# Cross-attention preparation moved into the channel-mix block, and all scaling of probabilities on GpSimd

**Profiler page.** One profiled execution on the slowest core, in us unless ns is written; L12 is line 12 of the kernel. 1 busy time (PEld: TensorE's weight loads), 2 busy tenths in 40 slices (PEclk: granted clock), 3 DMA queues, 4 the chain that ended last, 5 costly groups with the idle time before them and its releaser, 6 DMA issues. The chain is left out here.

```text
span 2204.5 us, 28077 instructions
## 1 busy us (share of the span) xinstructions
PE 2025.7 (92%) x9072; PEld 1613.7 (73%) x9072; DVE 1503.4 (68%) x2325; ACT 1184.5 (54%) x2617; POOL 140.1 (6%) x73
## 2 busy tenths in 40 slices
PE   5999999989999986999999999999957999999986
PEld 4777777768777765877878778787745777777764
DVE  7989888979889884554545545455434777767775
ACT  7667677767867664322222222222138677676661
POOL 0000000000000000010010100101010011111101
PEclk9999999999999998999999999999977999999998
DMA  4143424243343455332513325142240122120111
GB/s 154 67 163 115 153 96 181 100 168 112 136 153 125 162 201 184 123 104 69 172 48 124 100 72 171 40 133 96 76 157 15 34 63 62 62 61 30 62 32 45
DMA packets 116940, 232.67 MB, mean 106 GB/s; under 512 B 12731, under 2 KB 13499, under 8 KB 113765
## 3 DMA queue, kind: packets, MB, share of 16 engines
q1 hardware_dynamic: 102229, 197.85, 26.5%
q10 hardware_dynamic: 14608, 33.58, 3.9%
HBM read 180.73 MB, written 50.66 MB: 105 GB/s over the span
## 5 line engine op out<-in xcount | busy, mean ns | idle before, releaser
L1144 ACT ACTIVATE b_relu<-b_wide 128x512 f32<-128x512 f32 x128 | 76.5, 598 | 524.5 <-PE b_wide L83 524.5
L1228 DVE TENSOR_TENSOR b_sq<-b_relu 128x512 f32<-128x512 f32 x128 | 88.5, 692 | 250.4 <-ACT b_relu L1144 250.3
L81 PE MATMUL a_joint<-a_wt_hi 128*128 128x512 f32 x512 | 207.8, 406 | 24.7 <-issue 14.9
L81 PE MATMUL b_wide<-b_in_hi,w_hi 128*128 128x512 f32 x512 | 204.4, 399 | 20.6 <-POOL b_in_lo L1173 17.0
L82 PE MATMUL b_wide<-b_in_lo,w_hi 128*128 128x512 f32 x512 | 202.4, 395 | 0.0
L82 PE MATMUL b_back<-b_wv_lo,b_sq_hi 128*128 128x512 f32 x512 | 202.2, 395 | 0.0
L83 PE MATMUL b_back<-b_wv_hi,b_sq_lo 128*128 128x512 f32 x512 | 202.2, 395 | 0.0
L81 PE MATMUL b_back<-b_wv_hi,b_sq_hi 128*128 128x512 f32 x512 | 201.9, 394 | 0.0
L83 PE MATMUL b_wide<-b_in_hi,w_lo 128*128 128x512 f32 x512 | 201.9, 394 | 0.0
L83 PE MATMUL a_joint<-a_wt_hi,a_wt_lo 128*128 128x512 f32 x512 | 201.6, 394 | 0.0
L82 PE MATMUL a_joint<-a_wt_lo,a_wt_hi 128*128 128x512 f32 x512 | 201.3, 393 | 0.0
(11 more groups left out here) (196 smaller groups left out, 4821.3 us busy)
## 6 DMA issues: line engine op xcount, KB each, us to landing
a_wt<-w_dram SPq DMA_DIRECT2D x128, 512.0 KB, 3.2
b_w<-w_dram SPq DMA_DIRECT2D x128, 256.0 KB, 2.8
b_h<-h_scratch SPq DMA_DIRECT2D x9, 1024.0 KB, 5.5
a_x<-x_dram SPq DMA_DIRECT2D x8, 1024.0 KB, 5.2
h_scratch<-a_h ACTq DMA_DIRECT2D x8, 1024.0 KB, 4.5
x_scratch<-a_x ACTq DMA_DIRECT2D x8, 1024.0 KB, 6.2
wc_scratch<-a_k ACTq DMA_DIRECT2D x32, 256.0 KB, 2.0
rc_scratch<-a_going ACTq DMA_DIRECT2D x32, 256.0 KB, 2.0
```

What stands on the lines that cost most here:

```text
L81: nc.tensor.matmul(out, s_hi, m_hi, start=start, stop=False)
L1144: nc.scalar.activation(relu[:, o % 2], wide[o % 2][:], ACT.Relu).then_inc(relu_done.sem, 1)
L1228: nc.vector.tensor_tensor(sq[:, o % 2], relu[:, o % 2], relu[:, o % 2], ALU.mult).then_inc(sq_done.sem, 1)
```

**Old kernel.**

| | before |
|---|---|
| median of three runs (lowest, highest) | 2206.57 us (2205.67, 2207.56) |
| profiled execution | 2206.29 us |
| its span | 2204.5 us |
| PE busy | 2025.7 us, 92% |
| DVE busy | 1503.4 us, 68% |
| ACT busy | 1184.5 us, 54% |
| POOL busy | 140.1 us, 6% |
| mean granted TensorE clock | 0.972 |

**Task.**

```python
x = layernorm(x + rwkv(x))                 # time mix, then channel mix: x + rc * (relu(h @ Wk_c.T)**2 @ Wv_c.T)
q, k, v = x @ Wq.T + bq, ctx @ Wk.T + bk, ctx @ Wv.T + bv      # split in 16 heads
attn = softmax(einsum('bhnd,bhmd->bhnm', q, k), axis=-1)       # 2048 queries x 77 keys, each head
x = layernorm(x + einsum('bhnm,bhmd->bhnd', attn, v) @ Wo.T + bo)
x = layernorm(x + (x_g @ W1_g.T + b1_g) @ W2_g.T + b2_g)       # 8 groups of 512 tokens, each its own W1, W2
```

**Patch.** Phases B and C share one block, without a barrier between. Their tiles share memory: those of phase C lie over buffers of phase B that its last tile no longer needs, and the PSUM banks have one layout for both. The loads of phase C's weights, its keys and values, and the high and low parts of Wq, the keys and half of the values are spread over the hidden blocks of phase B's last tile. The transposes of tile 0's input stand before the last two blocks of that tile, and the queries and softmax of tile 0 are interleaved with the end of that tile's residual and layer norm on VectorE. `normalize` of all eight steps runs on GpSimd, in the order 4, 0, 5, root, 6, 1, 2, 7, 3, root. The statistics of the two layer norms of a period are taken row by row between other work of VectorE, some scores, reciprocals and attention steps stand in another order, and the feed-forward weight arrives in one DMA instead of four. Loops over `q` become Python loops, unrolled, in all phases. The core of the diff:

```diff
         def periods(eng, period, closing):
-            with eng.Fori(0, Q - 1) as q:
+            for q in range(0, Q - 1):
...
-def phase_b(nc, io, scratch, wk_hi, wk_lo):
+def phase_bc(nc, io, scratch, wk_hi, wk_lo, out):
...
+        ring = [wide[0], wide[1], bias_sum, spare]
+        sc = pairs
...
+            def attention_loads(o):
+
+                if o == 3:
+                    wide_ready.item(sp, Q - 1, B - 1, M)
+                    sp.dma_start(context[:], io["ctx"].rearrange("(m p) k -> p m k", p=P)).then_inc(s_context.sem, 16)
...
+                if o == 9:
+                    wide_ready.item(sp, Q - 1, B - 1, 2 * M)
+                    weight(wq_raw[:], "xwq", s_q_raw)
...
+            def keys_and_values(o):
+
+                if o in (6, 7):
+                    b = o - 6
+                    pe.wait_ge(s_context.sem, 16)
+                    pe.wait_ge(s_v_raw.sem, 16)
+                    if b > 0:
+                        pe.wait_ge(s_values_taken.sem, b)
+                    for m in range(M):
+                        last = nc.tensor.matmul(spare[0:KEYS, :], context[:, m, b * KEYS:(b + 1) * KEYS],
+                                                wv_raw[:, m], start=m == 0, stop=m == M - 1)
+                    last.then_inc(s_values.sem, 1)
...
+            def first_rows():
+
+                pe.wait_ge(s_consts.sem, 16 * 2)
+                x2_in[0].item(pe, 0, 0, 1)
+                relu_done.item(pe, Q - 1, B - 1, O)
+                bias_out.item(pe, Q - 1, B - 1, 1)
+                pe.wait_ge(s_keys_taken.sem, G)
+                for m in range(M):
+                    turned(x2[0][:], m, xt_ready)
...
+                        if last_tile:
+                            keys_and_values(o)
+                    if last_tile:
+                        first_rows()
                     narrow(O - 2)
                     narrow(O - 1)
...
+            pe.wait_ge(wq_lo_ready.sem, 2)
+            query(0, 0, 0)
+            query(0, 0, 1)
+            pe.wait_ge(kd_lo_ready.sem, B)
+            back_taken.item(pe, Q - 1, B - 1, 2)
+            scores(0, 0, 0)
+            back_taken.item(pe, Q - 1, B - 1, T)
+            scores(0, 0, 1)
+            query(0, 0, 2)
+            query(0, 0, 3)
+            scores(0, 0, 2)
...
@@ ScalarE, period of phase C
-                if more:
-                    normalize(q, b + 1, 5)
-                    normalize(q, b + 1, 6)
-                    normalize(q, b + 1, 7)
...
@@ GpSimd, phase C
+            def normalize(q, b, i):
+                pair, t = divmod(i, T)
+                span = pr[b % B][:, t, pair * PH * KEYS:(pair + 1) * PH * KEYS].rearrange("p (h k) -> p h k", k=KEYS)
+                share_ready.item(pool, q, b, i + 1)
+                nc.gpsimd.tensor_tensor(span, span, share[:, i].unsqueeze(2).to_broadcast([P, PH, KEYS]),
+                                        ALU.mult).then_inc(pr_ready[pair].sem, 1)
...
             def period(q, b, more):
                 add_output_bias(q, b)
+                if more:
+                    normalize(q, b + 1, 4)
+                    normalize(q, b + 1, 0)
+                    normalize(q, b + 1, 5)
                 root(q, b, 0)
+                if more:
+                    normalize(q, b + 1, 6)
+                    normalize(q, b + 1, 1)
+                    normalize(q, b + 1, 2)
+                    normalize(q, b + 1, 7)
+                    normalize(q, b + 1, 3)
                 root(q, b, 1)
...
@@ VectorE, period of phase C
-                norm_front(q, b, proj_taken, 0)
+                if more:
+                    shares(q, b + 1, 5)
+                statistics(q, b, 0, 3, proj_taken)
+                norm_front(q, b, 0)
                 if more:
                     largest(q, b + 1, 7)
-                norm_back(q, b, 0, x3_ready)
-                if more:
-                    shares(q, b + 1, 6)
                 if more > 1:
                     low_query(q, b + 2, 0)
+                norm_back(q, b, 0, x3_ready)
```

More of the change, by code:

```diff
@@ L991, in periods @@
             period(0, 1, True)
-            with eng.Fori(1, Q - 1) as q:
+            for q in range(1, Q - 1):
                 for b in range(B):
@@ L996, in periods @@
                 period(Q - 1, b, b + 1 < B)
+        G = M
+        PG = 2
+        STEPS = T * G // PG
+        PH = PG * HG
+        SLOTS = 3
+        ROWS = [min(P, GK - j * P) for j in range(KC)]
+        PIECE = 4 * M * C
+        KD = 4 * B * G * GK
+        VD = 4 * B * G * KC * P
+        PT = 4 * SLOTS * N
+        ot_hi = over("ot_hi", [P, M, N], wk_at, F32R)
+        ot_lo = over("ot_lo", [P, M, N], wk_at + PIECE, F32R)
+        context = over("context", [P, M, B * KEYS], wk_at)
+        values = over("values", [KEYS, B, C], wk_at + 4 * M * B * KEYS)
@@ new lines, in phase_bc @@
+        x2 = [over(f"x2_{b}", [P, T, C], wk_at + (2 + b) * PIECE) for b in range(B)]
+        wq_hi = over("wq_hi", [P, M, C], wk_at + HALF, F32R)
+        bv = over("bv", [P, C], wk_at + HALF)
+        wq_raw = over("wq_raw", [P, M, C], wk_at + HALF + PIECE)
+        wq_lo = over("wq_lo", [P, M, C], wk_at + HALF + PIECE, F32R)
+        wo_raw = over("wo_raw", [P, M, C], wk_at + HALF + 2 * PIECE)
+        wo_lo = over("wo_lo", [P, M, C], wk_at + HALF + 2 * PIECE, F32R)
+        wo_hi = over("wo_hi", [P, M, C], wk_at + HALF + 3 * PIECE, F32R)
@@ new lines, in phase_bc @@
+        wc_raw = over("wc_raw", [P, M, C], vd_at + 3 * PIECE)
+        wc_lo = over("wc_lo", [P, M, C], vd_at + 3 * PIECE, F32R)
+        wk_raw = mixf
+        wv_raw = over("wv_raw", [P, M, C], start["h2"])
+        pr = [over("pr0", [P, T, HEADS * KEYS], start["x1"]), over("pr1", [P, T, HEADS * KEYS], start["h2"])]
+        wc_hi = [over(f"wc_hi{m}", [P, C], start["sq" if m < 2 else "b2"] + m % 2 * 4 * C, F32R) for m in range(M)]
+        xt_hi, xt_lo, qt_hi, qt_lo, x3, bo = in_hi, in_lo, sq_hi, sq_lo, rc, acc
@@ new lines, in phase_bc, with col @@
+        bias = over("bias", [P, C], start["bias_row"])
+        c_cols = sb("c_cols", [P, 2 * M])
+        ident = sb("ident", [P, P])
+        most = sb("most", [P, 2, PG, HG])
+        share = sb("share", [P, STEPS, PH])
+        def col(name, m):
+            i = (COLS.index(name) - COLS.index("bq")) * M + m
+            return c_cols[:, i:i + 1]
+        ring = [wide[0], wide[1], bias_sum, spare]
+        sc = pairs
+        s_consts = sig("c_s_consts")
+        s_context = sig("c_s_context")
@@ new lines, in phase_bc @@
+        wq_hi_ready = sig("c_wq_hi_ready")
+        wq_lo_ready = sig("c_wq_lo_ready")
+        wo_hi_ready = sig("c_wo_hi_ready")
+        wo_lo_ready = sig("c_wo_lo_ready")
+        kd_hi_ready = sig("c_kd_hi_ready")
+        kd_lo_ready = sig("c_kd_lo_ready")
+        vd_hi_ready = sig("c_vd_hi_ready")
+        vd_lo_ready = sig("c_vd_lo_ready")
+        x2_in = [sig(f"c_x2_in{b}", 1, unit=16, batches=1) for b in range(B)]
+        wc_in = sig("c_wc_in", 1, unit=16)
+        bias_in = sig("c_bias_in", 1, unit=16)
@@ new lines, in phase_bc @@
+        pr_ready = [sig(f"c_pr_ready{pair}", T) for pair in range(G // PG)]
+        pt_ready = sig("c_pt_ready", G * KC)
+        pt_hi_ready = sig("c_pt_hi_ready", G * KC)
+        pt_taken = sig("c_pt_taken", G * KC)
+        pt_used = sig("c_pt_used", G * KC, places=SLOTS)
+        o_ready = sig("c_o_ready", G)
+        o_hi_ready = sig("c_o_hi_ready", G)
+        o_taken = sig("c_o_taken", G)
+        x2_read = sig("c_x2_read", 1)
+        bo_added = sig("c_bo_added", 1)
+        proj_ready = sig("c_proj_ready", T, places=T)
@@ new lines, in phase_bc, with segments, c_periods @@
+        y_ready = sig("c_y_ready", 1)
+        y_stored = sig("c_y_stored", 1, places=1, unit=16)
+        def segments():
+            for head in range(HG):
+                key = 0
+                while key < KEYS:
+                    chunk, row = divmod(head * KEYS + key, P)
+                    count = min(KEYS - key, P - row)
+                    yield head, key, chunk, row, count
+                    key += count
+        def c_periods(eng, period):
+            for q in range(0, Q - 1):
+                for b in range(B):
+                    period(q, b, 2)
+            for b in range(B):
+                period(Q - 1, b, B - 1 - b)
@@ L1015, in _ @@
                 piece(i)
-            with sp.Fori(0, Q) as q:
+            for q in range(0, Q):
                 for b in range(B):
@@ L1048, in _ @@
             pe.wait_ge(ones_ready.sem, 1)
-            with pe.Fori(0, Q) as q:
+            for q in range(0, Q):
                 for b in range(B):
@@ new lines, in _ @@
+            back_taken.item(pe, Q - 1, B - 1, 2)
[5 more added lines that the diff above has]
+            scores(0, 0, 2)
+            x2_in[1].item(pe, 0, 0, 1)
+            for m in range(M):
+                q_taken.item(pe, 0, 0, m + 1)
+                turned(x2[1][:], m, xt_ready)
+            scores(0, 0, 3)
+            query(0, 1, 0)
```

(138 more changed lines are left out.)

1195 lines of the change are left out of this document (512 added, 683 removed).

**Outcome.** New time over old: 0.9693, so faster.

The changed kernel takes 2138.7 us (median of four runs, 2138.54 to 2140.2) against 2206.95 us for the kernel before (four runs): a ratio of 0.9693, 95% interval 0.9676 to 0.971, or 68 us less. The profiled execution took 2140.2 us.

A forecast was written before the change was run, and what follows sets the result against it. The prediction took idle waits at the hand-over from phase B to C as the main cost, with TensorE busy in full mid-tile in C's periods. 2206.6 - 45 (hand-over) - 8 (periods, unrolling included) = 2153 us, range 2128 to 2180.

The forecast's parts named there:

- 45 us for the hand-over: Phase B to phase C: predicted gain, 98 us before less 40 remaining less 13 moved ahead.
- 8 for all the rest: Phase C's periods: predicted gain of 1 us a tile, 8 us in all, unrolled loops included.
- The idle gap between the phases: Phase B's end to first transposes of probabilities: about 98 us, of which about 56 were estimated as waits.
- the 56 that the prediction estimated: Gap before the change: waits for loads, weight splits and first softmax, beside some 42 us of products at full rate.
- Forty microseconds are left of the gap: Gap after the change: some 40 us, for tile 0's softmax on ScalarE, 24 us for eight steps plus some twelve casts.
- Keys, values and transposes cost 13 us where they go: Phase B's last tile: 13 us of the gap's difference only move ahead; keys and values take about 11 us.
- Unrolled loops had no term of their own: All phases: loop unrolling was counted only within the 8 us gained in phase C's periods.
- VectorE and ScalarE relieved, 1 us a tile, 8 in all: Phase C's periods: VectorE gives up four 792 ns instructions, ScalarE 32 smaller; TensorE already busy, so only 1 us a tile.
- The way to the other side, GpSimd at 8 us a scaling: Phase C: scaling at 8 us, not 1.5, makes tiles 71 us, kernel near 2220 us; chance of slower 0.03.

**Why the prediction was right, and where its sum was not.**

The time of 2138.7 us lies within the range of 2128 to 2180, and the direction held. The sum behind it, 45 us for the hand-over and 8 for all the rest, did not: the traces show 32 us for the hand-over and 34 for the rest. Two errors of unlike sign met, and that the total came out close is luck.

**The main cause of the measured outcome.** The change gains in three places, cut at the first product of the channel mix and at the first transposes of probabilities: 15.4 us in the time mix, 32.1 us from there over the hand-over, 18.6 us in the periods of the attention, together the 66.1 us between the spans of 2204.5 and 2138.4. Four parts of the change make it up. Unrolling the loops, alone in the kernel before, saved 18.3 us, most of it in the time mix (16.0) and some in the channel mix and hand-over (3.2). The preparation hidden under the channel mix's last tile is the largest part of the hand-over. With it put behind the last product and the rest of the changed kernel as it is, the kernel took 2157.2 us, 18.5 more, and the hand-over 16.9 us more. The other 12.0 us of the hand-over remain for the missing barrier and the interleaved first softmax, which no run splits. The 18.6 us of the periods come from their new order together with the scaling on GpSimd.

**The idle gap between the phases is where the largest gain lies: right.** The prediction took 98 us between the last product of the channel mix and the first transposes. It is 97.9 before (1594.3 to 1692.2) and 49.1 after (1595.6 to 1644.7). TensorE's longest waits in the gap of the kernel before:

```profile
PE c_ring L1504 <- DMA c_ident<-ident_dram: 22.8, 1, 22.8
...
PE c_sc L81 <- ACT c_pr L1733: 11.0, 6, 7.3
PE c_ring L1578 <- DVE c_vd_lo L1917: 6.0, 1, 6.0
```

They are the waits for loads, for the first exponentials and for the split of the values. All idle time in the gap is 42.5 us, not the 56 that the prediction estimated. TensorE was busy for the other 55.4, at a mean granted clock of 0.75, with products that take 47.0 us in the changed kernel (33.3 in the gap, 13.7 moved ahead of it), not 42.

**Forty microseconds are left of the gap: 9 too few.** The prediction took the scalings on GpSimd as free at that place. In GpSimd's order the root of the channel mix's last layer norm stands ahead of them, and VectorE delivers its input at 1638.8, 17 us after the reciprocal of the fourth step at 1621.6. All four scalings that TensorE needs come after it. With the root behind them the gap took 40.1 us (1596.3 to 1636.4) and the kernel 2130.3 us. That the 40.1 meets the forecast 40 is in part luck. The prediction filled the forty with ScalarE's work. In that run ScalarE is busy for 26.8 of the 40.1 us, with 2.4 to 2.6 us a step of exponentials and not 3, and TensorE for 33.1, with queries and scores. TensorE's first transposes need four of the eight steps only, and the exponentials of the eighth end behind them, at 1637.9.

**Keys, values and transposes cost 13 us where they go: 6 too few.** The prediction priced the moved work, and its products do take 13.7 us. The channel mix lasts 16.7 us longer from its first to its last product, although unrolling its loops alone had made it 2.4 shorter: 19 us. Besides the products there are 1.4 us of waiting for the first values, and 0.5 us a tile in the tiles before, where nothing was added (92.2 us from root to root, 91.7 with unrolled loops alone). The cause of those 0.5 us was not tried.

**Unrolled loops had no term of their own: 18 us missing.** The prediction counted them within the 8 us of the periods. With the loops of the kernel before unrolled and nothing else, it took 2189.0 us instead of 2207.3. At a turn of the loop in the time mix TensorE idled 4.1 us, listed as "issue", and then ran at a granted clock of 0.50 for over 4 us: 7.1 and 5.7 us for the two longest tiles. TensorE's waits in the kernel before list 14.9 us of "issue" for one group of the time mix, the longest 4.1 us; the changed kernel's list 2.1 us. The prediction argued only from the phases that the change names.

**VectorE and ScalarE relieved, 1 us a tile, 8 in all: less than half of the 18.6, and for the wrong reason.** A steady tile (from GpSimd's root in the first layer norm of one period to that of the next) took 63.8 us at full clock and 65.3 where the clock dipped, not 62, and takes 61.9 now. The prediction read a stretch in which TensorE is busy in full and missed the wait at the end of each period. Moving all scaling to GpSimd in the kernel before gave nothing (2208.9 us against 2207.3), although it took 8 us a tile off ScalarE. What TensorE waited for at the end of each period was VectorE. After its last addition it took four statistics in a row, 2.5 us, before the low parts of the next tile's probabilities; VectorE's and TensorE's timelines of the kernel before:

```profile
1820.43 2.47 DVE L1990 BATCH_NORM_STATS2 c_stats<-c_x 128x6 f32<-128x512 f32 x4
```

```profile
1824.19 0.66 PE L1578 MATMUL c_ring<-c_ident,c_pr 128*128 128x128 f32 x4 [2.25 <-DVE c_pt_lo L1942]
```

With these statistics put back in a row in the changed kernel, and the scaling left on GpSimd, it took 2165.5 us, and the periods 519.2 us, longer than the 512.3 of before. With them spread out and the scaling left on VectorE and ScalarE it took 2146.7 us, 8.0 more than the changed kernel: its steady tiles take 63.5 us, all at full clock. So of a steady tile the new order alone removes 0.3 us and the dips of the clock, and the move of the scaling, worth nothing in the old order, another 1.6 us. VectorE was not relieved by it. Four scalings of 0.8 us went, but its four additions of the attention's bias take 1.44 us each instead of 0.67 while GpSimd scales, and it is busy 47.5 us a tile instead of 46.8.

**The clock adds to short waits.** This was no term of the sum. With a wait of 2.2 to 2.3 us a tile, two of five steady tiles in the kernel before and four of five in the one with the statistics back in a row show a granted clock of 0.97 and take 65.2 to 65.4 us; the others show 1.00 and take 63.7 or 63.8. With one of 0.66 us all steady tiles show 1.00 and take 61.9. From root to root the five steady tiles gain 12.6 us, of which 9.6 are at the same clock (1.9 each) and 3.0 are the dips. The last three stretches gain another 7.8, and the stretch from the first transposes to the first root loses 1.8.

**The way to the other side, GpSimd at 8 us a scaling: not met.** A scaling took 1.22 us alone and 1.35 on average, against 1.5 forecast and 0.79 on VectorE, and eight of them fit in a tile of 62 us.

**What to carry to other kernels.**

Before costing a change that also unrolls loops, read TensorE's waits for long ones named "issue" in every phase, and add what the clock loses behind each. Such a wait can also be for another engine: the 10.5 us of "issue" in the hand-over were for GpSimd's scalings. Relieving an engine pays only once its instructions in front of the awaited one are out of the way: look at what stands in its order between the last input and the output that the bottleneck waits for, and spread that first. When work moves to an idle engine, ask what its program order puts ahead of it; here one small root delayed four scalings whose inputs had long been ready. Ask also what the old engine does beside it: here the additions on VectorE doubled in length and used up what the four scalings had left.

**What the runs showed of the hardware.**

A wait of 2.2 to 2.3 us on TensorE once in some 64 us went with a mean granted clock of 0.97 in two to four of five tiles, and a wait of 0.66 us at the same place with none; the 1.65 us between them went with up to 3.4 us of a tile.

VectorE and GpSimd hold each other up where both work. In a steady period of the changed kernel VectorE's four additions of the bias take 1.44 us each on average beside GpSimd's scalings, and 1.71 at most. With the scaling on VectorE and ScalarE they take 0.67, and 0.69 at most. GpSimd's three scalings beside them take 4.8 us instead of 3.7.

In the hand-over of the changed kernel another instruction is hit. Four scalings by the root on VectorE, which take 1.9 us together elsewhere, took 6.31 us while GpSimd scaled probabilities and made the low parts of Wo. VectorE's and GpSimd's timelines:

```profile
1648.78 6.31 DVE L2091 TENSOR_SCALAR b_rc<-b_rc,b_mv,b_rstd 128x512 f32<-128x512 f32 x4
1655.01 0.68 DVE L1902 TENSOR_TENSOR c_pt_lo<-b_wide,c_pt_hi 128x512 fp32r<-128x512 f32 x1
```

```profile
1645.76 3.56 POOL L1833 TENSOR_TENSOR c_pr<-c_pr,b_share 128x616 f32<-128x616 f32 x3
1649.28 5.06 POOL L1848 TENSOR_TENSOR c_wo_lo<-c_wo_raw,c_wo_hi 128x1024 fp32r<-128x1024 f32 x2
```

The low parts that TensorE awaited came behind it, at 1655.0, and TensorE waited 3.0 us. GpSimd was hardly slower there (1.2 us a scaling). With GpSimd's root behind four scalings the same four took 4.84 us, again beside GpSimd. The Trainium skill, "SBUF — State Buffer", section "Who interferes with whom", says that VectorE in a two-port mode, which tensor_scalar can enter, and GpSimd exclude each other for whole instructions. The 6.31 us agree with that. In the steady periods the scalings by the root took 0.54 us each, 0.55 at most, with an instruction of the same form on the same tile. GpSimd stands idle beside them there: VectorE runs them from 1818.5 to 1820.4 in one tile, and GpSimd has nothing from 1815.0 to 1826.4.
